# A two-layer graph network with routed experts on one core: order of the experts' copies, overlap of attention blocks, and placement of small loads

## The edit

- `TILES` is 71, the most that can be needed; what needs an even number uses `EVEN` = 72.
- `experts`: ScalarE copies the next tile's turned rows ahead of the last gelu of this tile; gamma and beta are loaded from ScalarE's queue at the start.
- `attention` (layer 1): block 0 is written out ahead of a loop over blocks 1 to 3; the last head's evacuation and combination are done in the first head of the next block, those of the last block after the loop.
- `project`: a_src and a_dst come in one load for each 128 values and are spaced out by GpSimd; the bias is loaded before x and waited for at its use; GpSimd computes every second low part.
- `residual_gate`: router weights, gamma and beta are loaded after the first two parts of x; gamma and beta are waited for at their use; GpSimd does one of the four products of each listing step.

```diff
-TILES += TILES % 2
+EVEN = TILES + TILES % 2
...
# project
-            for k, a in enumerate((a_src, a_dst)):
-                for h in range(H):
-                    c, r = divmod(h * D, P)
-                    sp.dma_start(AB[r:r + D, c, k * H + h:k * H + h + 1], a[h:h + 1, :].rearrange("a d -> d a")).then_inc(w_loaded, 16)
+            for k, a in enumerate((a_src, a_dst)):
+                for c in range(KC):
+                    part = a[c * (P // D):(c + 1) * (P // D), :].rearrange("h d -> (h d)").rearrange("(p o) -> p o", o=1)
+                    sp.dma_start(AV[:, c, k:k + 1], part).then_inc(a_loaded, 16)
...
# project, GpSimd, after the constants
+            pool.wait_ge(zeroed, 1)
+            pool.wait_ge(a_loaded, 32 * KC)
+            for h in range(H):
+                c, r = divmod(h * D, P)
+                nc.gpsimd.tensor_copy(AB[r:r + D, c, :]..., AV[r:r + D, c, :]).then_inc(spaced, 1)
...
+            for n in range(1, NU, 2):
+                pool.wait_ge(hi_done, n + 1)
+                nc.gpsimd.tensor_tensor(UV[:, n // 2, :, 3, :], TM[:, 1], UV[:, n // 2, :, 2, :], ALU.subtract).then_inc(low_done, 1)
...
# project, VectorE
-                low(n - 1)
+                if n % 2:
+                    low(n - 1)
             move(T + NU - 1)
-            low(NU - 1)
...
# attention, ScalarE
-                        if t == 4 and h > 0:
-                            evacuate(h - 1)
-                evacuate(H - 1)
+                        if t == 4 and not (first and h == 0):
+                            evacuate(iu, ih, h - 1)
+            rows_block(0, True)
+            with act.Fori(1, NB) as ib:
+                rows_block(ib, False)
+            evacuate(NB * U * H, NB * H, -1)
...
# attention, VectorE
-                    if u > U and 0 <= u % U - 7 < PARTS:
-                        combine(u // U - 1, u % U - 7)
-                for part in range(PARTS):
-                    combine(H - 1, part)
+                    if 0 <= u % U - 7 < PARTS:
+                        if u > U:
+                            combine(ip, ih, it, u // U - 1, u % U - 7)
+                        elif not first:
+                            combine(ip, ih, at(it - NI), -1, u % U - 7)
+            rows_block(0, True)
+            with dve.Fori(1, NB) as ib:
+                rows_block(ib, False)
+            for part in range(PARTS):
+                combine(NB * H * PARTS, NB * H, (NB - 1) * NI, -1, part)
...
# residual_gate, GpSimd instead of VectorE
+                pool.wait_ge(tiled, g + 1)
+                nc.gpsimd.tensor_tensor(AA[:, v, 0, :], AT[:, v, :], nth, ALU.mult).then_inc(counted, 1)
...
# experts, ScalarE
             def gelu_part(s):
-                if s >= 2:
-                    act.wait_ge(down, s - 1)
                 for v in range(HV):
+                    if v == HV - 1 and s + 1 < TILES:
+                        x_part(s + 1)
+                    if v == 0 and s >= 2:
+                        act.wait_ge(down, s - 1)
                     act.wait_ge(biased, s * HV + v + 1)
                     nc.scalar.activation(GT[:, s % 2, 4 * v:4 * v + 4, :], HB[:, (s * HV + v) % 2], ACT.Gelu).then_inc(gelued, 1)
...
             for s in range(TILES):
                 gelu_part(s)
-                if s + 1 < TILES:
-                    x_part(s + 1)
```

More of the change, by code:

```diff
@@ L100, in constants @@
     nc.gpsimd.iota(slots[:], pattern=[[1, TILES]], base=0, channel_multiplier=0, allow_small_or_imprecise_dtypes=True).then_inc(made, 1)
-    nc.gpsimd.iota(turns[:], pattern=[[16, TILES // 2], [0, 2]], base=0, channel_multiplier=0, allow_small_or_imprecise_dtypes=True).then_inc(made, 1)
+    nc.gpsimd.iota(turns[:], pattern=[[16, EVEN // 2], [0, 2]], base=0, channel_multiplier=0, allow_small_or_imprecise_dtypes=True).then_inc(made, 1)
     nc.gpsimd.iota(places[:], pattern=[[1, P]], base=0, channel_multiplier=0, allow_small_or_imprecise_dtypes=True).then_inc(made, 1)
@@ L104, in constants @@
     nc.gpsimd.iota(own[:], pattern=[[0, 1]], base=0, channel_multiplier=1, allow_small_or_imprecise_dtypes=True).then_inc(made, 1)
-    nc.gpsimd.iota(spare[:], pattern=[[0, TILES // 2], [P, 2]], base=N + 2 * P - 1, channel_multiplier=1, allow_small_or_imprecise_dtypes=True).then_inc(made, 1)
+    nc.gpsimd.iota(spare[:], pattern=[[0, EVEN // 2], [P, 2]], base=N + 2 * P - 1, channel_multiplier=1, allow_small_or_imprecise_dtypes=True).then_inc(made, 1)
     nc.gpsimd.memset(tri[:], 0.0).then_inc(made, 1)
@@ L136, in project @@
         WC = sb("WC", [P, KC, C], F32)
+        AV = sb("AV", [P, KC, 2], F32)
         AB = sb("AB", [P, KC, 2 * H], F32)
@@ L157, in project @@
         ph = ps("ph", [P, 2, 2, 512], F32)
-        w_loaded, bias_loaded, zeroed, w_turned, w_copied, folded, w_ready = (sem(n) for n in
-            ("w_loaded", "bias_loaded", "zeroed", "w_turned", "w_copied", "folded", "w_ready"))
+        w_loaded, a_loaded, bias_loaded, zeroed, spaced, w_turned, w_copied, folded, w_ready = (sem(n) for n in
+            ("w_loaded", "a_loaded", "bias_loaded", "zeroed", "spaced", "w_turned", "w_copied", "folded", "w_ready"))
         x_loaded = [sem(f"x_loaded{g}") for g in range(8)]
@@ L162, in project @@
             ("stats", "std", "scaled", "normed", "turned", "xt_ready", "projected", "h_out", "dve_chain"))
-        s_ready, s_turned, s_out, s_stored, maxes, all_max, args, exps, risen, hi_done = (sem(n) for n in
-            ("s_ready", "s_turned", "s_out", "s_stored", "maxes", "all_max", "args", "exps", "risen", "hi_done"))
+        s_ready, s_turned, s_out, s_stored, maxes, all_max, args, exps, risen, hi_done, low_done = (sem(n) for n in
+            ("s_ready", "s_turned", "s_out", "s_stored", "maxes", "all_max", "args", "exps", "risen", "hi_done", "low_done"))
         if mask is not None:
@@ L200, in _ @@
                                  w_cols[:, c * P:(c + 1) * P, :].rearrange("h p f -> p h f")).then_inc(w_loaded, 16)
-            sp.wait_ge(zeroed, 1)
             for k, a in enumerate((a_src, a_dst)):
-                for h in range(H):
-                    c, r = divmod(h * D, P)
-                    sp.dma_start(AB[r:r + D, c, k * H + h:k * H + h + 1], a[h:h + 1, :].rearrange("a d -> d a")).then_inc(w_loaded, 16)
+                for c in range(KC):
+                    part = a[c * (P // D):(c + 1) * (P // D), :].rearrange("h d -> (h d)").rearrange("(p o) -> p o", o=1)
+                    sp.dma_start(AV[:, c, k:k + 1], part).then_inc(a_loaded, 16)
+            if bias is not None:
+                sp.dma_start(BI[:], bias.rearrange("(a e) -> a e", a=1).broadcast_to([P, DM])).then_inc(bias_loaded, 16)
             for g in range(8):
                 sp.dma_start(HB[:, 4 * g:4 * g + 4, :].rearrange("p (t b) d -> p t b d", b=2), xv[:, 2 * g:2 * g + 2]).then_inc(x_loaded[g], 16)
-            if bias is not None:
-                sp.dma_start(BI[:], bias.rearrange("(a e) -> a e", a=1).broadcast_to([P, DM])).then_inc(bias_loaded, 16)
             if diagonal is not None:
@@ L238, in _ @@
                 fill(pool, made, eye32, none)
+            pool.wait_ge(zeroed, 1)
+            pool.wait_ge(a_loaded, 32 * KC)
+            for h in range(H):
+                c, r = divmod(h * D, P)
+                nc.gpsimd.tensor_copy(AB[r:r + D, c, :].rearrange("p (k h) -> p k h", k=2)[:, :, h], AV[r:r + D, c, :]).then_inc(spaced, 1)
             pool.wait_ge(maxes, 1)
             nc.gpsimd.partition_all_reduce(MA[:], MX[:], P, bass.bass_isa.ReduceOp.max).then_inc(all_max, 1)
+            for n in range(1, NU, 2):
+                pool.wait_ge(hi_done, n + 1)
+                nc.gpsimd.tensor_tensor(UV[:, n // 2, :, 3, :], TM[:, 1], UV[:, n // 2, :, 2, :], ALU.subtract).then_inc(low_done, 1)
         @block.tensor
@@ L275, in _ @@
                 pe.wait_ge(made, IDENTS)
-            pe.wait_ge(w_loaded, 16 * n_w)
+            pe.wait_ge(w_loaded, 16 * KC)
             for c in range(KC):
@@ L282, in _ @@
             pe.wait_ge(w_copied, 1)
+            pe.wait_ge(spaced, H)
             for c in range(KC):
@@ L430, in _ @@
                     scale(i + 1)
+                if i == 1 and bias is not None:
+                    dve.wait_ge(bias_loaded, 16)
                 if i:
@@ L463, in rise @@
                     dve.wait_ge(hi_done, n - 1)
+                if n % 2 and n >= 2:
+                    dve.wait_ge(low_done, n // 2)
                 e = EX[:, g, :, h:h + 1]
@@ L540, in _, with evacuate, rows_block @@
         def _(act):
[L541 to L548, removed]
+            def evacuate(iu, ih, h):
+                act.wait_ge(summed, iu + (C_SUM + U * (h + 1)))
+                act.wait_ge(combined, ih + (h + 1))
+                nc.scalar.copy(OE[:, h % 2].rearrange("p (a n) g l d -> p a (n g l d)", n=PER),
+                               po[:, h % 2, :, 0:PER * 3 * W]).then_inc(evacuated, 1)
+            def rows_block(ib, first):
+                at = (lambda v: v) if first else act.snap
```

(83 more changed lines are left out.)

5 lines of the change are left out of this document (removed).

## The computation

```python
x = x + _L0_gnn_ref(_layernorm(x), adj, W, a_src, a_dst)        # alpha = softmax over adj of leaky_relu(e_src + e_dst); elu(alpha @ h)
x = x + _L0_ffn_ref(_layernorm(x)[None], Wg, bg, W1, b1, W2, b2)[0]
x = x + _L1_gnn_ref(_layernorm(x), adj, W, a_src, a_dst, bias)  # same attention, 8 heads of 32, plus bias
x = x + _L1_ffn_ref(_layernorm(x)[None], gamma, beta, Wr, br, W1, b1, W2, b2)[0]
# one ffn:  top 2 of 8 experts, w = softmax(top two logits)
#           y = sum_e w_e * (gelu(xn @ W1[e] + b1[e]) @ W2[e] + b2[e])
```

## The kernel as it stood

| | |
|---|---|
| median of 3 runs | 2681.52 us (2675.82 to 2681.87) |
| profiled execution | 2683.75 us, span 2681.8 us |
| mean granted TensorE clock | 0.914 |
| PE busy | 2277.1 us (85%) |
| DVE busy | 1869.3 us (70%) |
| ACT busy | 1517.5 us (57%) |
| POOL busy | 386.0 us (14%) |
| start to start of one tile's up product, layer 0 experts | 7.24 us (1232.66 to 1239.90) |
| the same, layer 1 experts | 4.44 us (2550.08 to 2554.52) |

### One profiled run, no edit

One profiled execution on the slowest core, in us unless ns is written; L12 is line 12 of the kernel. 1 busy time (PEld: TensorE's weight loads), 2 busy tenths in 40 slices (PEclk: granted clock), 3 DMA queues, 4 the chain that ended last, 5 costly groups with the idle time before them and its releaser, 6 DMA issues. The chain is left out here.

```text
span 2681.8 us, 88160 instructions
## 1 busy us (share of the span) xinstructions
PE 2277.1 (85%) x35590; PEld 2175.2 (81%) x35590; DVE 1869.3 (70%) x3035; ACT 1517.5 (57%) x1795; POOL 386.0 (14%) x317
## 2 busy tenths in 40 slices
PE   6569999999639999999661998998998996488887
PEld 5469999999639999999551998998998995377776
DVE  6869898988564444444267997997997996544444
ACT  5568887877502222222145998997997995122222
POOL 1000000000013333333100000000000000055554
PEclk9679999999559999999885998998998996599999
DMA  7741211210536222222222102002002004163333
GB/s 245 259 165 37 64 50 50 66 35 11 189 123 199 37 39 39 37 37 39 39 77 72 52 27 82 27 27 89 21 27 89 27 3 166 54 178 61 61 61 44
DMA packets 132072, 201.37 MB, mean 75 GB/s; under 512 B 22960, under 2 KB 83792, under 8 KB 131408
## 3 DMA queue, kind: packets, MB, share of 16 engines
q1 hardware_dynamic: 87504, 140.42, 15.9%
q0 software_dynamic: 27648, 38.36, 8.9%
q10 hardware_dynamic: 16512, 16.78, 1.8%
HBM read 140.79 MB, written 54.73 MB: 73 GB/s over the span
## 5 line engine op out<-in xcount | busy, mean ns | idle before, releaser
L647 PE MATMUL L1a_po<-L_UV,L1a_M 128*128 128x132 f16 x8192 | 727.5, 223 | 95.1 <-DVE L1a_M L589 95.1
L647 PEld LDWEIGHTS L1a_po<-L_UV,L1a_M 128*128 128x128 fp8e4 x8192 | 725.3, 99 | 95.7 <-issue 95.7
L649 PE MATMUL L1a_po<-L_UV,L1a_MB 128*128 128x66 f16 x8192 | 727.3, 194 | 0.0
L649 PEld LDWEIGHTS L1a_po<-L_UV,L1a_MB 128*128 128x128 fp8e4 x8192 | 723.3, 99 | 0.0
L557 ACT ACTIVATE L1a_SS<-L1a_SB,L_BIGD 128x1024 fp8e4<-128x1024 f32 x608 | 640.9, 1145 | 14.7 <-DVE L1a_M L589 12.7
L714 ACT ACTIVATE L0a_SS<-L0a_SB,L_BIGD 128x1024 fp8e4<-128x1024 f32 x384 | 412.9, 1144 | 82.2 <-DVE L0a_M L748 82.2
L589 DVE TENSOR_TENSOR L1a_M<-L1a_SS,L1a_MB 128x512 uint32<-128x512 uint32 x512 | 351.5, 687 | 49.9 <-PE L1a_po L649 17.6
L1251 ACT ACTIVATE L0e_GT<-L0e_HB 128x512 f32<-128x512 f32 x144 | 90.1, 629 | 413.0 <-DVE L0e_HB L1280 413.0
L579 DVE TENSOR_SCALAR L1a_SS<-L1a_SB,L_NEGD 128x1024 uint8<-128x1024 f32 x416 | 310.7, 748 | 18.0 <-issue 12.6
L811 PE MATMUL L0a_po<-L_UV,L0a_M 128*128 128x130 f16 x4096 | 259.4, 223 | 32.9 <-DVE L0a_M L746 22.2
L818 PE MATMUL L0a_po<-L_UV,L0a_M 128*128 128x65 f16 x8192 | 280.1, 194 | 0.0
(11 more groups left out here) (313 smaller groups left out, 2655.0 us busy)
## 6 DMA issues: line engine op xcount, KB each, us to landing
L0p_rows<-in_adj SPq DMA_DIRECT2D x32, 512.0 KB, 5.0
mask_t<-L0p_blk ACTq DMA_DIRECT2D x8, 2048.0 KB, 11.8
L0a_MB<-mask_t SPq DMA_DIRECT2D x16, 1024.0 KB
L0e_W<-in_L_ffn_W SPq DMA_DIRECT2D x16, 1024.0 KB, 7.0
L1a_SB<-L_s_rows SPq DMA_DIRECT2D x32, 512.0 KB
L1a_MB<-mask_t SPq DMA_DIRECT2D x16, 1024.0 KB
L0a_SB<-L_s_rows SPq DMA_DIRECT2D x16, 512.0 KB
L1e_W<-in_L_ffn_W SPq DMA_DIRECT2D x16, 512.0 KB, 4.9
```

Source lines behind the costliest of these rows:

```text
L647: nc.tensor.matmul(o[:, 0:2 * W], m1[:, u % NM, q, bi, bj], uv, start=j == 0 and at == 0, stop=j == NT - 1, skip_group_check=True)
L649: last = nc.tensor.matmul(o[:, 2 * W:3 * W], mb[:, t, q, bi, bj], uv[:, W:2 * W], start=False, stop=j == NT - 1, skip_group_check=True)
```

## Timing with the edit

New time over old: 0.969, so faster.

| | before | after |
|---|---|---|
| median of 4 runs | 2680.66 us (2675.82 to 2681.87) | 2596.16 us (2594.90 to 2599.89) |
| ratio | | 0.969, 95% interval 0.9674 to 0.9707 |
| profiled execution | 2683.75 us, span 2681.8 | 2597.01 us, span 2595.2 |
| mean granted TensorE clock | 0.914 | 0.916 |

What follows compares the result with a forecast made beforehand. The prediction saw the largest gain in TensorE's wait for ScalarE's copy in layer 1's experts. Terms summed to 104 us, less 12 us held back: 2681.5 - 92 = 2590 us, 2562 to 2622 in 8 of 10 cases.

Steps and rivals of the forecast that it cites:

- the order of ScalarE's work in layer 1's experts: Layer 1's experts: up product waits for the copy behind the gelu; copying first saves 0.6 us per tile, 43 us.
- layer 0 gains nothing from the order: Layer 0's experts: TensorE has no such gap there, so the new order of ScalarE's work gains nothing.
- One tile fewer: Experts of both layers: one tile less saves 7.2 us in layer 0 and about 3.8 us in layer 1, 11 us.
- Block boundaries: Layer 1's attention: TensorE idles at three block boundaries; 8 of 12 us come back at each, 24 us.
- The low parts and the listing on GpSimd: Projections: 20 us leave VectorE, half given back, 10 us gained; listings: 4 x 1.35 us in each layer, 10 us.
- Small loads: Four stage starts: fewer and later small loads save perhaps 6 us, less the spacing on GpSimd.
- Held back for the unseen: Whole kernel: 12 us taken off the summed gain for contention and waits not seen.
- The forecast way to a slower kernel: Both projections wait for GpSimd's low parts, several times VectorE's 1.25 us, 80 us each; near 2740 us; slower: chance 0.03.

## Afterwards

### Why the prediction came out right, and which of its steps were wrong

**The main cause is the order of ScalarE's work in layer 1's experts.** The prediction read that the up product waited for the copy of the turned rows, which stood behind the gelu, and counted 0.6 us for each of 71 tiles, 43 us. With the copy put back behind the gelu the changed kernel took 2640.6 us, 44.4 more; with the new order alone in the kernel before, that one took 52.4 us less. The stage itself went from 335.2 to 286.7 us. A tile went from 4.44 to 3.74 us: 0.7 us, so the term was a little small. Over all the tiles that makes 50 us; some 4 us of it are lost at the stage's start, where seven tiles are 3.9 to 5.6 us apart. There the chain of waits has pieces of 3.8 to 6.1 us in it, between 2321 and 2358 us, in which GpSimd's scatters land. That layer 0 gains nothing from the order was right: 531.5 us with it and 531.0 without.

**One tile fewer, counted as 11 us.** Mis-sized. With 72 tiles the experts took 4.4 us more. The tile's 7.2 and 3.7 us on TensorE are there, but the stretch from the last up product to the end of the stage is 3.3 and 1.7 us longer with 71 tiles. The whole kernel took 16.6 us more, because in layer 1's attention, whose code is the same, TensorE made six pauses of 3 to 4 us in place of three (756.3 us in place of 743.9); that part was not foreseen and its cause is open.

**Block boundaries, counted as 24 us.** The prediction took TensorE's 12 us of idle time at each of the three boundaries for the price of evacuating and combining the last head there, and counted 8 us back from each. Near in size: the attention of layer 1 became 27.5 us shorter and TensorE's idle time at the three boundaries fell from 36.4 to 11.2 us. The step held one cause where there are at least two. With the last head's work put back at the end of its block, and block 0 still written out ahead of VectorE's and ScalarE's loops, only 18 us returned; the other 5 to 9 us belong to block 0 being written out, which spares VectorE one of three pauses of 2.8 to 4.5 us at the turn of its loop. That the sum came so near is in part luck: the same attention code took 756.3 us with 72 tiles in the experts, which is only 15 us less than before. With such swings the split between the two causes is rough too.

**The low parts and the listing on GpSimd, counted as 10 + 10 us gained.** The change gave GpSimd every second low part of the projections and one of four products of each listing step. This step of the prediction failed, in sign. It took VectorE and GpSimd for engines that work side by side and asked only how slow GpSimd would be. In the trace they exclude each other: a VectorE operation of 2.29 us took 4.21 us beside one of GpSimd's of 2.08 us, and a GpSimd one took 4.24 us beside VectorE's. So each operation that was moved put some 2.1 us of waiting in place of 1.3 us of work. With all of it given back to VectorE the kernel took 2588.6 us, 7.6 us less than the changed kernel. The Trainium skill, page "SBUF — State Buffer", section "SBUF: two separate sides", states this as a rule: the pair of ports that the two share is an exclusive lock, held for a whole instruction, between GpSimd and a VectorE operation in a 2-port mode, or one with two inputs in SBUF if GpSimd's reads SBUF as well. The trace agrees: the added time is 1.8 to 2.2 us each time, against 2.1 to 2.3 us for the other engine's whole instruction.

**Small loads, counted as 6 us.** Mis-sized, and the larger part has a cause that the step doesn't name. With the small loads of the two projections as before the kernel took 10.3 us more, all of it in layer 1's projection. There the sixteen loads of one column each, which hold the sync queue for 7.8 us ahead of x, make the first statistics of x 3.9 us later. Some 6 us are the bias: behind x it landed 10.5 us after its issue, and VectorE, which waited for it before going on, stood for 7.7 us. Moved ahead of x it cost no wait, so this gain came from loading it earlier and not later. In layer 0, which has no bias, nothing was gained. The moved loads of the gates weren't tried alone; in the gate of layer 1 ScalarE had waited 6.1 us for beta before and doesn't now, and with the listing back on VectorE that gate took 105.4 us against 109.7 before, so some 4 us more may be theirs.

**Held back for the unseen, 12 us.** The terms summed to 104 us. GpSimd's share came out 28 us lower (20 us of gain that turned into 8 us of loss), the tile 7 us lower in its stages, the loads 4 us higher, or 8 with the gate's, the order and the boundaries 5 to 13 us higher: 78 to 90 us, of 84.5 measured. The total of 92 us is better than its terms by luck: the 12 us held back for contention covered less than half of GpSimd's 28 us, and loads, order and boundaries, which came out above their terms, made up much of the rest.

The forecast way to a slower kernel was that GpSimd takes several times VectorE's 1.25 us for a low part and both projections wait for it, 80 us each. It looked at the right place with the wrong mechanism: GpSimd takes 2.1 us, and the loss, 8 us in all, comes from the two engines taking turns.

### What to carry to other kernels

When one engine makes several results for the engine that sets the pace, look at which of them is due first: here ScalarE's gelu, due a tile later, stood ahead of a copy that was due at once, and changing their order was worth more than all else. The same holds for loads: one that is waited for early belongs ahead of the large ones. Before work is moved from a full VectorE to an idle GpSimd, check what VectorE does in that moment. In these traces it took turns with GpSimd when it combined two tensors from SBUF, copied or scaled within it; where all its work is of this kind, the move pays only if GpSimd's own time is below VectorE's. Put a tail of a loop's body into the next turn, and count the turn of the loop itself as a cost.

### What the runs showed of the hardware

- VectorE and GpSimd stood still for one another for about the length of the other's instruction: a copy of 128x32 fp32 took 2.16 us in place of 0.20, a product of 128x1024 fp32 3.15 us in place of 1.21, an fp16 comparison of two tensors (128x2048) 4.21 us in place of 2.29, an fp16 tensor_scalar 2.34 us in place of 0.51, and GpSimd's 2.08 us became 4.24. One of the two ran at its usual speed each time. GpSimd's indirect DMA instructions in the experts had no effect of that size: in 121 of 132 cases VectorE's 128x1024 fp32 copy took 0.69 or 0.70 us beside them, and in the others up to 0.96.
- At a turn of the loop over blocks VectorE paused for 1.7 to 4.5 us without a wait that the profile shows, and TensorE for 3.1 to 3.9 us where the last head's work no longer held it up; with one tile more in another stage TensorE made six such pauses in place of three.
- A DMA of one column of 32 values (128 bytes) held the sync queue about as long as one of 512 KB: issuing 8 of them took 3.7 to 5.8 us, issuing the 8 of x 4.3 to 5.0 us.
- A load of the bias issued behind the eight of x landed 10.5 us after its issue, and 4.7 us after it when issued ahead of them.
